# Leaky-score attention, its beginning: the key scale from the weights, copies by halves, grouped column steps, an early table load

### What does this kernel compute?

```python
h = jnp.maximum(_layernorm(x, axis=-1), 0.0)
x = x + _L2_gnn_ref(adj, h, L2_gnn_W, L2_gnn_attn)

def _L2_gnn_ref(adjacency, features, W, attn):
    h = features @ W
    a1 = attn[:OUT_F, 0]
    a2 = attn[OUT_F:, 0]
    s1 = h @ a1
    s2 = h @ a2
    e = jax.nn.leaky_relu(s1[:, None] + s2[None, :], negative_slope=ALPHA)
    e = jnp.where(adjacency > 0, e, NEG_BIG)
    attention = jax.nn.softmax(e, axis=1)
    h_prime = attention @ h
    return jax.nn.elu(h_prime)
```

### Which lines change?

`FAR_S2` is 4 x 512. The scale of `near` is now taken from `wpow[:, WS]`, a power of two at or below the largest entry of W2 a1 and W2 a2, times `FAR_S2`, instead of from the largest spread key value. The copy of the turned keys, and the scaling into `near`, are done in halves of 1024 keys, each with its own semaphore count. The copy of the fifth keys comes after the scale and the two small products of s1. In `shift_columns` several independent passes share one wait. ScalarE evaluates one exponential of a constant column behind `near`.

```diff
@@ -1000,6 +1000,7 @@
         elu_up = [at(A_F + 20480 + 1024 * b, [D], F32) for b in range(2)]
         elu_down = [at(A_F + 22528 + 1024 * b, [D], F32) for b in range(2)]
         LOG_UP = float(np.log(E_UP))
+        FAR_S2 = 4.0 * 512.0
         l2c, l2p, keys_split = sem("l2_consts"), sem("l2_dve_step"), sem("l2_keys_split")
         keys_turned, over_kept, fifth_kept = sem("l2_keys_turned"), sem("l2_keys_over"), sem("l2_keys_fifth")
         s2_out, span_ok, near_ok = sem("l2_s2_spread"), sem("l2_span"), sem("l2_near")
@@ -1025,21 +1026,23 @@
             none, up, above, lk = (cw[:, i, :] for i in range(4))
             count = [base]
 
-            def step(ins):
-                count[0] += 1
-                ins.then_inc(done, 1)
+            def step(*passes):
+                for ins in passes:
+                    count[0] += 1
+                    ins.then_inc(done, 1)
                 eng.wait_ge(done, count[0])
-            step(vec.tensor_scalar(none, nearest[:, r, 1], -0.25, -0.75, ALU.min, ALU.max))
-            step(vec.tensor_scalar(none, none, 0.25, 2 * NEG, ALU.add, ALU.mult))
-            step(vec.tensor_scalar(up, nearest[:, r, 1], span[:, 3:4], None, ALU.mult))
-            step(vec.tensor_tensor(up, up, s12[:, r, 0], ALU.add))
-            step(vec.tensor_scalar(above, up, 2.0 ** 126, 0.0, ALU.min, ALU.max))
+            over, fifth = ab_cols[:, :, 0], ab_cols[:, :, 1]
+            step(vec.tensor_scalar(none, nearest[:, r, 1], -0.25, -0.75, ALU.min, ALU.max),
+                 vec.tensor_scalar(up, nearest[:, r, 1], span[:, 3:4], None, ALU.mult))
+            step(vec.tensor_scalar(none, none, 0.25, 2 * NEG, ALU.add, ALU.mult),
+                 vec.tensor_tensor(up, up, s12[:, r, 0], ALU.add))
+            step(vec.tensor_scalar(above, up, 2.0 ** 126, 0.0, ALU.min, ALU.max),
+                 vec.tensor_scalar(lk, up, 0.2, 0.0, ALU.mult, ALU.add),
+                 vec.tensor_tensor(over, s1_over[:, r], none, ALU.subtract),
+                 vec.tensor_tensor(fifth, s1_fifth[:, r], none, ALU.add))
             step(vec.tensor_scalar(above, above, 0.8, 0.0, ALU.mult, ALU.add))
-            step(vec.tensor_scalar(lk, up, 0.2, 0.0, ALU.mult, ALU.add))
             step(vec.tensor_tensor(lk, lk, above, ALU.add))
-            step(vec.tensor_tensor(ab_cols[:, :, 0], s1_over[:, r], none, ALU.subtract))
-            step(vec.tensor_tensor(ab_cols[:, :, 1], s1_fifth[:, r], lk, ALU.subtract))
-            step(vec.tensor_tensor(ab_cols[:, :, 1], ab_cols[:, :, 1], none, ALU.add))
+            step(vec.tensor_tensor(fifth, fifth, lk, ALU.subtract))
             hi, mid, lo = (shift_cols[:, r, 3 + i::6] for i in range(3))
             step(vec.tensor_copy(hi, ab_cols))
             step(vec.tensor_tensor(ab_rest, ab_cols, hi, ALU.subtract))
@@ -1057,17 +1060,19 @@
                     last = pe.transpose(tp(w, BF16)[0:ROWS, P * t:P * t + P], key_cols[:, t, ROWS * w:ROWS * w + ROWS],
                                         ident[:])
                 last.then_inc(keys_turned, 1)
-            pe.wait_ge(over_kept, 1)
             for c in range(C):
+                if c % 2 == 0:
+                    pe.wait_ge(over_kept, c // 2 + 1)
                 last = pe.matmul(psum[:, 4 + c, :], ones_b[0:3, :], keys_over[0:3, CH * c:CH * c + CH], start=True, stop=True)
-            last.then_inc(s2_out, 1)
+                if c % 2:
+                    last.then_inc(s2_out, 1)
 
             def rows(c):
                 pe.wait_ge(shift_ok, c + 1)
                 if c:
                     pe.wait_ge(A.sim, c * T - ROWS_AHEAD + 2)
                 else:
-                    pe.wait_ge(near_ok, 1)
+                    pe.wait_ge(near_ok, 2)
                 into = psum[:, 4, :].bitcast(BF16)
                 for t in range(TC):
                     last = pe.transpose(into[0:ROWS, P * t:P * t + P], shift_cols[:, TC * c + t, :], ident[:])
@@ -1122,10 +1127,16 @@
         def l2_scalar(act):
             A = A2
             act.wait_ge(keys_turned, 1)
-            act.activation(keys_over[0:ROWS, :], tp(0, BF16)[0:ROWS, :], ACT.Copy).then_inc(over_kept, 1)
+            for half in range(2):
+                keys = slice(N // 2 * half, N // 2 * half + N // 2)
+                act.activation(keys_over[0:ROWS, keys], tp(0, BF16)[0:ROWS, keys], ACT.Copy).then_inc(over_kept, 1)
             act.wait_ge(span_ok, 1)
-            act.activation(near, psum[:, 4:8, :].rearrange("p a b -> p (a b)"), ACT.Identity, scale=span[:, 2:3]
-                           ).then_inc(near_ok, 1)
+            for half in range(2):
+                act.wait_ge(s2_out, half + 1)
+                act.activation(near[:, N // 2 * half:N // 2 * half + N // 2],
+                               psum[:, 4 + 2 * half:6 + 2 * half, :].rearrange("p a b -> p (a b)"), ACT.Identity,
+                               scale=span[:, 2:3]).then_inc(near_ok, 1)
+            act.activation(tiny[:, 10:11], ones32[:, 0:1], ACT.Exp)
 
             def rows_kept(c):
                 act.wait_ge(rows_ok, c + 1)
@@ -1203,17 +1214,14 @@
             step(dve.tensor_tensor(rest, two, hi, ALU.subtract))
             step(dve.tensor_copy(mid, rest))
             dve.tensor_tensor(lo, rest, mid, ALU.subtract).then_inc(keys_split, 1)
-            dve.wait_ge(keys_turned, 2)
-            dve.tensor_copy(keys_fifth[0:ROWS, :], tp(1, BF16)[0:ROWS, :]).then_inc(fifth_kept, 1)
-            dve.wait_ge(s2_out, 1)
-            spread = psum[:, 4:8, :].rearrange("p a b -> p (a b)")
-            step(dve.tensor_reduce(span[:, 0:1], spread, AX_X, ALU.max, apply_absolute_value=True))
-            step(dve.tensor_scalar(span[:, 1:2], span[:, 0:1], 1e-30, 4.0, ALU.max, ALU.mult))
+            step(dve.tensor_scalar(span[:, 1:2], wpow[:, WS:WS + 1], FAR_S2, None, ALU.mult))
             dve.reciprocal(span[:, 2:3], span[:, 1:2]).then_inc(span_ok, 1)
             step(dve.tensor_scalar(span[:, 3:4], span[:, 1:2], 1.25, None, ALU.mult))
             s1 = s12[:, :, 0]
             step(dve.tensor_scalar(s1_over, s1, 0.8, None, ALU.mult))
             step(dve.tensor_scalar(s1_fifth, s1, 0.2, LOG_UP, ALU.mult, ALU.add))
+            dve.wait_ge(keys_turned, 2)
+            dve.tensor_copy(keys_fifth[0:ROWS, :], tp(1, BF16)[0:ROWS, :]).then_inc(fifth_kept, 1)
 
             def nearest_half(k):
                 t, half = k // 2, k % 2
@@ -1224,8 +1232,9 @@
                                          nearest[:, t, 0:1] if half else -2.0, ALU.subtract, ALU.max,
                                          nearest[:, t, half:half + 1]).then_inc(nearest_ok, 1)
 
-            dve.wait_ge(near_ok, 1)
             for k in range(2 * TC):
+                if k < 2:
+                    dve.wait_ge(near_ok, k + 1)
                 nearest_half(k)
             dve.wait_ge(nearest_ok, 2 * TC)
             shift_columns(dve, dve, l2p, count[0], 0)
```

### Where does the old version spend its time?

One profiled execution on the slowest core, in us unless ns is written; L12 is line 12 of the kernel. 1 busy time (PEld: TensorE's weight loads), 2 busy tenths in 40 slices (PEclk: granted clock), 3 DMA queues, 4 the chain that ended last, 5 costly groups with the idle time before them and its releaser, 6 DMA issues. The chain is left out here.

```text
span 1039.0 us, 22306 instructions
## 1 busy us (share of the span) xinstructions
PE 860.0 (83%) x8326; PEld 590.1 (57%) x8352; DVE 797.6 (77%) x1448; ACT 694.3 (67%) x882; POOL 198.2 (19%) x303
## 2 busy tenths in 40 slices
PE   2547899999968988446988995957999999999996
PEld 2435666666645756322554553623777677677665
DVE  3987678888844566667997676658999999999991
ACT  3976666667641010334776786526999999999995
POOL 1015000000045892500221001110111211121121
PEclk9858899999989999676998998987999999999999
DMA  9910000000000000000000001694000000000000
GB/s 341 414 52 1 1 1 1 1 0 1 1 11 1 2 1 1 1 1 1 1 1 1 2 1 48 167 265 98 12 13 10 15 15 10 10 21 10 11 22 13
DMA packets 24928, 40.97 MB, mean 39 GB/s; under 512 B 2080, under 2 KB 21792, under 8 KB 22816
## 3 DMA queue, kind: packets, MB, share of 16 engines
q1 hardware_dynamic: 20272, 35.92, 10.9%
q10 hardware_dynamic: 4592, 4.20, 1.2%
HBM read 31.72 MB, written 8.39 MB: 39 GB/s over the span
## 5 line engine op out<-in xcount | busy, mean ns | idle before, releaser
L1559 ACT ACTIVATE arena<-arena,row_min 128x2048 fp8e4<-128x2048 f32 x128 | 258.0, 2016 | 15.5 <-DVE row_min L1535 15.5
L1475 PE MATMUL psum<-arena 128*128 128x512 f16 x512 | 156.7, 393 | 28.7 <-DVE row_min L1535 16.6
L1535 DVE CUSTOM_DVE_ANT_0 arena<-psum,arena 128x1024 f32<-128x1024 f32 x128 | 156.4, 1224 | 21.7 <-ACT arena L1559 10.3
L1535 DVE CUSTOM_DVE_ANT_0 arena<-psum,arena,row_min 128x1024 f32<-128x1024 f32 x128 | 162.5, 1280 | 0.6 <-PE psum L1475 0.6
L1488 PEld LDWEIGHTS psum<-byte_bit,arena 128*128 128x128 fp8e4 x2048 | 124.1, 98 | 44.3 <-issue 24.8
L1488 PE MATMUL psum<-byte_bit,arena 128*128 128x128 bf16 x2048 | 137.0, 220 | 7.6 <-ACT arena L1567 7.5
L619 PE MATMUL psum<-arena 128*128 128x512 f16 (+1 forms) x384 | 92.9, 379 | 1.0 <-POOLq L146 1.0
L380 POOL TENSOR_SCALAR arena<-arena,cols 128x256 f32<-128x256 f32 x56 | 30.3, 559 | 309.0 <-DVE cols L358 309.0
L1498 PEld LDWEIGHTS psum<-arena 128*128 128x128 fp8e4 x2048 | 76.2, 97 | 21.2 <-issue 0.7
L1567 ACT ACTIVATE arena<-psum 128x512 int32<-128x512 f32 x128 | 77.6, 607 | 15.2 <-PE psum L1488 14.4
L1498 PE MATMUL psum<-arena 128*128 128x64 f16 x2048 | 81.1, 193 | 0.6 <-issue 0.6
(11 more groups left out here) (228 smaller groups left out, 1677.7 us busy)
## 6 DMA issues: line engine op xcount, KB each, us to landing
arena<-adj SPq DMA_DIRECT2D x16, 1024.0 KB, 8.1
qk_rows<-arena SPq DMA_DIRECT2D x16, 256.0 KB, 4.2
arena<-qk_rows SPq DMA_DIRECT2D x12, 256.0 KB, 5.7
arena<-qk_rows SPq DMA_DIRECT2D x4, 768.0 KB, 13.5
arena<-x ACTq DMA_DIRECT2D x1, 2048.0 KB, 28.9
x_save<-arena SPq DMA_DIRECT2D x1, 2048.0 KB, 6.9
arena<-qk_rows SPq DMA_DIRECT2D x16, 128.0 KB, 5.8
arena<-x_save SPq DMA_DIRECT2D x16, 128.0 KB, 2.0
```

Of the source, the lines that this page charges most:

```text
L1475: last = pe.matmul(psum[:, 2 * buf + c, :], q4[:, h, bass.ds(n * P, P)], k4[:, h, HB * q + CH * c:HB * q + CH * c + CH], start=True, stop= ...
L1535: dve.tensor_tensor_reduce(ms[h % 4][:, q], psum[:, 2 * buf:2 * buf + 2, :].rearrange("p a b -> p (a b)"), m3[par][:, HB * q:HB * q + HB], ...
L1559: act.activation(picks[:, h].rearrange("p (a b) -> p a b", a=2), ms[h % 4], ACT.Sign, bias=row_min[:, 1, h:h + 1], scale=-1.0, saturate=Fa ...
```

### How fast was the old version?

| | before |
|---|---|
| time, median of 3 (lowest to highest) | 1037.48 us (1037.31 to 1038.48) |
| the profiled execution's own time | 1040.81 us |
| its span | 1039.0 us |
| PE busy | 860.0 us (83%) |
| DVE busy | 797.6 us (77%) |
| ACT busy | 694.3 us (67%) |
| POOL busy | 198.2 us (19%) |
| mean granted TensorE clock | 0.925 of full speed |

### What did the forecast say?

The prediction took one chain of small ScalarE, TensorE and VectorE operations at the attention stage's head as the bound, no engine being saturated. 5.0 + 0.6 + 0.7 = 6.3 us saved gave 1031.2 us, range 1029.2 to 1033.2.

### Did it help?

| | before | after |
|---|---|---|
| time, median of 16 runs each | 1037.66 us | 1030.83 us |
| profiled execution's own time | 1040.81 us | 1029.84 us |
| its span | 1039.0 us | 1028.2 us |
| attention stage in the trace | 193.56 us | 184.73 us |
| first sum, from the stage's start | 33.35 us | 27.40 us |

A forecast was written before the change was run, and what follows sets the result against it.

The forecast's parts named there:

- the three gains: Head of the third layer's attention stage: 5.0 us to the first maximum pass, 0.6 in shift columns, 0.7 from table load.
- The first term: From the broadcast matmuls to the first maximum pass: without the reduction and with halves, that pass starts 5.0 us earlier.
- its first step: TensorE starts the broadcast matmuls when its transposes end, about 453.92, with half the keys copied first.
- The shift columns: In the shift columns, ten waits remain of 15 steps at 0.21 us; five passes without one cost perhaps 0.08 each: 0.6 us saved.
- Loading the exponential's table early: Between first scores and first exponential: the 1.28 us load moves to idle ScalarE; between 0.6 and 1.28 arrives, 0.7 summed.
- should come off the end unchanged: Barriers divide the stages, so what the chain at the attention stage's head loses shortens the end by as much: 6.3 us.
- the other side that the prediction named: TensorE's clock at the first sums: several more score-and-sum groups at the lower clock lose 8 us and over, about 1039.5 us.

### Why was the prediction right, and by what?

The main cause of the measured 6.8 us is the shorter chain at the head of the attention stage: the first sum starts 27.40 us into the stage instead of 33.35, 5.9 us earlier, and a second trace of the changed kernel gave 27.39. The sum of the three gains came out at 5.94 us (0.11 lost again in the maximum passes), where 6.3 had been predicted.

- The first term, 5.0 us up to the first maximum pass, measured 4.61. The reduction alone is worth 2.45 (with the scale from the weights and nothing else, the first pass came at 9.02 us of the stage instead of 11.47). The other 2.16 are the copying and scaling in halves with the moved copy of the fifth keys, by subtraction. The term was mis-sized at its first step: TensorE was taken to finish its transposes when it did before, 4.3 us into the stage. They took 3.42 us instead of 2.64, nearly all of it at the lower granted clock, and the broadcast matmuls began at 5.02. The clock gave part back: the four matmuls took 1.18 us instead of 1.88. The transposes before, to hold against the 3.42 us after:

```profile
451.27 2.64 PE L1057 MATMUL psum<-ident,arena 128*12 128x128 bf16 x32 [3.38 <-DVE arena L1205]
```

- The shift columns, 0.6 us by ten waits instead of fifteen, measured 0.66. A pass without a wait cost the 0.08 us that was guessed.
- Loading the exponential's table early, 0.6 to 1.28 us with 0.7 in the sum: the way from the shift columns to the first sum became 0.78 us shorter in the two traces, and taking the early exponential out of the changed kernel moved the first sum back by 0.59. The load alone is therefore worth 0.59; TensorE must finish its fourth group of scores first, as the prediction argued, and that hides the rest of the 1.28.
- The step that failed is that what this chain loses "should come off the end unchanged", with the loop behind it taken as equally long. The loop's length changed with TensorE's granted clock. In the changed kernel the first sums came 5.9 us earlier, but the low stretch of the clock that they fell in ended at 38.9 us of the stage instead of 36.9: three groups of scores and sums ran at the lower clock where it had been one, and 3.7 us were lost. This is the other side that the prediction named (several groups more at the lower clock, 8 us and over; it read 0.42 us a matmul for that, where the row of the first sum has 0.40), and it happened in part. On the other hand the changed kernel lacked a low stretch that begins about 112 us into the stage, which cost the first trace of the kernel before 6.3 us, and two more traces of it 4.8 and 3.2. So the profiled stage shrank by 8.83 us, not by 5.94.
- That it was the clock is shown by its record in the traces. The loop behind the first sum took 157.3 to 165.7 us in nine traces of kernels that share it; less half of the time that TensorE spent there at the lower clock, it took 149.3 to 150.3 us in all nine.
- That this can cancel the whole chain was shown by leaving out only the early table load: in its trace the first sum came 5.35 us earlier than before, and the stage was as long as before (193.50 against 193.56 us). The median time was 1036.54 us: the 0.6 us that this load is worth in the chain came with 5.7 us of time, as six of its ten executions took 1036.4 us or more and only three of the changed kernel's 24 took over 1035.

The total was therefore right partly by luck: the chain alone, off the median before, would give 1037.66 - 5.94 = 1031.7 us, and the other 0.9 us are a balance: in the traced pair 3.7 us were lost, and 6.3 inside the stage and 1.9 outside it were won. What the clock holds of the medians cannot be read. Of the executions without a trace only the time and the mean granted clock are known, and the three traced ones of the kernel before took 1040.8 to 1044.0 us, above its median, so they cannot stand for it. Five pairs of kernels bear on it, each with and without the change or a part of it: the first sums came 26.3 us earlier in all, the medians fell by 25.6, and single pairs were off by 0.9 to 6.4 us. This fits a chain that comes off whole on the average, and does not prove it. Why the clock falls at a later pause in one kernel and not in another stays open; the pauses between blocks of 512 queries are as long in both (groups of 3.92 and 4.05 us where others take 2.18), and unused matmuls at all pauses did not settle it.

### What carries over to other kernels?

Judge a change at the head of a stage by two numbers: when the first work of the loop starts, and how long the loop takes behind it. The first is the change's and repeats, here to about 1 us; the second may hold several microseconds of granted clock that an edit elsewhere moves, so a part's worth should not be read from the difference of two total times alone. Look at all single times too: where they fall in two clusters, the median jumps from one to the other when the commoner one changes. A value that bounds the data, known early, can replace one that is measured on the data, and it is worth the whole wait for the measurement (here 2.45 us), not only its busy time (2.29).

### What did the runs show of the hardware?

- The same TensorE loop, at the same instructions, took 157.3 to 165.7 us in nine traces; less half of its time at the lower granted clock it took 149.3 to 150.3, so the clock accounts for all but 1 us of the scatter. A group of 3 score and 12 sum matmuls takes 4.08 us at the lower level (1.2 GHz) and 2.18 at the higher (2.4 GHz), and a low stretch at a pause between two blocks of queries cost 3.2 to 6.3 us in the three traces of the kernel before. The Trainium skill, "TensorE: Matmul & The Clock Gate", section "Part 1: The HAM clock gate (the "warmup" mystery)", says that the throttled clock is the default, which activity releases, and that the number of matmuls at the low clock varies between runs of one kernel. The traces agree on the kernel before (one, four and one low-clock groups at its first sums); the changed kernel had three in both of its traces, and the two stages agreed to 0.01 us.
- The clock can stay low while TensorE is nearly without gaps: in the kernel with only the scale taken from the weights, five groups in a row (19.9 us) ran low, with TensorE busy for 19.21 of the first 19.22 us of them.
- A table load on ScalarE takes 1.28 us, and the exponential behind it starts 0.02 us after its end (473.58 + 1.28, then 474.88, in the changed kernel without the early load). The Trainium skill, "ScalarE: Activation LUTs", section "What ACT_TABLE_LOAD costs", gives about 1283 ns and another 1380 of drain for every switch; the first agrees, the second did not show here, where the measurement decides.
- Small VectorE passes with no wait between them start 0.07 to 0.08 us apart, those that wait for the one before 0.19 to 0.26.
